# Third layer's matrix rows, weights and gathered rows loaded at other places in a four-layer graph network kernel

## The chip, the cores and the metric

The kernel runs on one core of a Trainium2 chip. The metric is the device time of one execution in microseconds (us), the median of the runs. Five engines work side by side, each with its own list of instructions: TensorE (PE, whose weight loads are listed as PEld), VectorE (DVE), ScalarE (ACT), GpSimd (POOL) and SyncE (SP). SP does no arithmetic; here it issues most transfers between HBM (the large memory outside the core) and SBUF (the memory on the core, 128 partitions). Engines meet through semaphores: a finished instruction or a landed transfer raises one, another engine waits for its value.

## The reference, cut to what matters

A graph has 3125 nodes with 64 features each and 53125 directed edges (`src`, `dst`), sorted by `dst`. Four layers follow each other, each as `x = x + layer(relu(layernorm(x)))`. Two of them matter here.

The second layer (L1 in the names) is an attention layer whose values are made of gathered source rows, eight harmonics per edge and a small network over 64 edge features:

```
tp   = (x_src[:, :, None] * edge_sh[:, None, :]).reshape(n_edges, 64 * 8)
f    = concatenate([x_src, tp]) * mlp(edge_inv)          # 576 numbers per edge
edge_v   = f.reshape(n_edges, 4, 144) * sqrt(relu(alpha))[:, :, None]
node_out = segment_sum(edge_v.reshape(n_edges, 576), dst, 3125)
return node_out @ W_out                                   # 576 x 64
```

The third layer (L2 in the names) is two graph convolutions with a batch normalization between them:

```
deg  = segment_sum(w, d);  dinv = where(deg > 0, rsqrt(deg), 0)
conv(x, W, b) = segment_sum((x @ W)[s] * (dinv[s] * w * dinv[d])[:, None], d) + b
h = relu(gamma * batchnorm(conv(x, W1, b1)) + beta);  return conv(h, W2, b2)
```

## The kernel before, in words

Nodes are padded to 3200 and held as 25 blocks of 128. Edges are held in 440 steps of 128 slots, four steps to a group (U = 4), 110 groups; two sets of buffers alternate (RING = 2). Each phase of a layer is a "Block": every engine gets its own list of instructions for it, and no engine starts the next Block before all have finished this one. Between layers `renew()` puts two barriers around the clearing of the semaphores.

**The value stage of the second layer** (`layer1_values`, lines 1607 to 1810). For each group SP issues, in this order: the gathered source rows R (line 1706, 128 KB, from a copy in HBM), the hidden rows g2 of the small network (line 1712, two transfers), and the one-hot matrices H (line 1716). Ahead of R it waits until POOL has used up the buffer two groups earlier (`s_x`), ahead of g2 until PE has (`s_k`), ahead of H until PE's segment sums have (`s_seg`). POOL then multiplies R with four head weights into xa (line 1643), with the first weight into the last 64 columns of xs (line 1647), makes one of the group's four wide products (line 1651), and scatters two columns of adjacency entries into a 3200 x 3200 matrix in HBM (line 1657). ACT makes the other three wide products (line 1688). PE multiplies g2 with the third weight matrix (line 1792), DVE multiplies that with xs into Y (line 1739, two steps at a time), PE sums Y by destination with H (line 1779), and DVE adds the sums to the accumulators `l1acc` (line 1730). The loop over groups runs in hardware, two groups to an iteration, the first iteration written out apart; for every group DVE reads four block numbers into registers.

**The output stage** (`layer1_output`, lines 1813 to 1902). DVE scales the accumulators, PE transposes them (line 1890) and multiplies them with W_out (lines 1901 and 1902), ACT copies between (lines 1873 and 1874), DVE adds to x (line 1863). SP issues only the two transfers of W_out (lines 1834 and 1835).

**The third layer** (`layer2`, lines 847 to 952). Eleven buffers A (HELD = 11) hold 128 matrix rows each, 1600 KB per buffer. A first Block `l2_start` does three things at once: SP issues the eleven loads of A (line 870); ACT issues four loads of the weights (line 876) and four of the bias and normalization rows (line 878), then takes the square root of the degrees (line 880), then waits until all eight of its loads have landed (line 881); DVE makes dinv (lines 888 to 894). The second Block `l2_norm` is the layer normalization on DVE (lines 195 to 203, 907 and 908), with one square root on ACT (line 913). The third, `matrix_product` (lines 955 to 1029), streams the 25 blocks of rows through PE (line 998), SP loading rows into freed buffers (line 977). After a batch normalization the second `matrix_product` runs over the rows in the reverse part of the order, the last eleven being still there.

Of the kernel before, what the change touches and what calls it, by code (L numbers as in the profile page):

```python
# [40 lines left out]
W = 4 * P  # L41
# [9 lines left out]
HELD = 11  # L51
CHUNKS = [(f, min(BANK, NP - f)) for f in range(0, NP, BANK)]
# [36 lines left out]
def apart(eng, sem):  # L89

    eng.sem_inc(sem, 1)


def bc(ap, shape):
    return ap.broadcast_to(shape)
# [30 lines left out]
def program(nc, a, out):  # L126
    with ExitStack() as ctx:
# [19 lines left out]
        c = Kernel(sb=sb, pb=pb, sem=sem, a=a, out=out, ctx=ctx)  # L147
# [18 lines left out]
        rows = nc.dram_tensor("rows", (NP, D), F32, kind="Internal").ap()  # L166
# [17 lines left out]
        c.table = nc.dram_tensor("table", (NP, 2 * D), F32, kind="Internal").ap()  # L184
        prepare(nc, c)
        renew()
        for layer in (layer0, layer1, layer2, layer3):
            layer(nc, c)
            renew()
# [657 lines left out]
def layer2(nc, c):  # L847


    sb, sem, a = c.sb, c.sem, c.a  # L850
    full = [P, BLOCKS, D]
    st = ExitStack()
    with st:
        A = [sb(f"l2A{j}", [P, NP], F32, st) for j in range(HELD)]
        h = sb("l2h", full, F32, st)
        dinv = sb("l2dinv", [P, BLOCKS], F32, st)
        t = Scratch(s=sb("l2s", [P, BLOCKS], F32, st), w=sb("l2w", full, F32, st))
        real = sb("l2real", [P, 1], F32, st)
        Wt = [sb(f"l2W{i}", [P, D], F32, st) for i in range(2)]
        row = sb("l2row", [P, 4, D], F32, st)  # L860
        sums = sb("l2sums", [P, D], F32, st)
        mean = sb("l2mean", [P, D], F32, st)
        s_in = sem("l2_in"); s_v = sem("l2_v"); s_q = sem("l2_q"); s_r = sem("l2_r")
        s_A = [sem(f"l2A{j}") for j in range(HELD)]
        rows_of = c.adj[0:NP * NP, :].rearrange("(b p d) a -> b p (d a)", p=P, d=NP)
        with nc.Block("l2_start") as block:
            @block.sync
            def _(sp):
                for j in range(HELD):
                    sp.dma_start(A[j][:], rows_of[j]).then_inc(s_A[j], 16)  # L870

            @block.scalar
            def _(act):
                for i in range(2):
                    for half in range(2):
                        act.dma_start(Wt[i][half * D:(half + 1) * D, :], a[f"l2_W{i + 1}"]).then_inc(s_in, 16)
                for i, k in enumerate(("l2_b1", "l2_gamma", "l2_beta", "l2_b2")):
                    act.dma_start(row[:, i, :], a[k].partition_broadcast(P)).then_inc(s_in, 16)
                act.wait_ge(s_q, 1)
                nc.scalar.activation(t.s[:], t.s[:], ACT.Sqrt).then_inc(s_r, 1)  # L880
                act.wait_ge(s_in, 16 * 8)

            @block.vector
            def _(dve):
                V = nc.vector
                v = Chain(dve, s_v)

                v.link(V.tensor_scalar(t.s[:], c.deg[:], 1.0, None, ALU.add))
                v.link(V.tensor_scalar(dinv[:], t.s[:], 0.0, None, ALU.is_gt))
                V.tensor_scalar(t.s[:], t.s[:], 1e-30, None, ALU.max).then_inc(s_q, 1)  # L890
                dve.wait_ge(s_r, 1)
                v.link(V.reciprocal(t.s[:], t.s[:]))
                v.link(V.tensor_tensor(dinv[:], dinv[:], t.s[:], ALU.mult))
                v.link(V.tensor_scalar(real[:], c.iota_p[:], float(N - (BLOCKS - 1) * P), None, ALU.is_lt))

        s_v = sem("l2n_v"); s_q = sem("l2n_q"); s_r = sem("l2n_r")
        with nc.Block("l2_norm") as block:
            @block.vector
            def _(dve):
                V = nc.vector  # L900
                v = Chain(dve, s_v)

                def root(ins):
                    ins.then_inc(s_q, 1)
                    dve.wait_ge(s_r, 1)
                layernorm_relu(v, V, root, c.x, h, t)
                v.link(V.tensor_tensor(h[:], h[:], bc(dinv[:].unsqueeze(2), full), ALU.mult))
                v.link(V.tensor_tensor(c.x[:], c.x[:], bc(row[:, 3:4, :], full), ALU.add))

            @block.scalar  # L910
            def _(act):
                act.wait_ge(s_q, 1)
                nc.scalar.activation(t.s[:], t.s[:], ACT.Sqrt).then_inc(s_r, 1)
# [41 lines left out]
def matrix_product(nc, c, name, conv, A, s_A, rows_of, h, Wt, dinv, dest, bias):  # L955

    sb, pb, sem = c.sb, c.pb, c.sem
# [4 lines left out]
    groups = [(b, min(4, BLOCKS - b)) for b in range(0, BLOCKS, 4)]  # L962
    with ExitStack() as st:
        oT = sb(name + "oT", [P, NP], F32, st)
# [4 lines left out]
        s_x = sem(name + "x")  # L969
# [355 lines left out]
MPAD = M1 + 1  # L1325


def layer1(nc, c):
# [7 lines left out]
    with st:  # L1336
# [50 lines left out]
        acc = sb("l1acc", [P, BLOCKS, MPAD], F32, st)  # L1387
        layer1_values(nc, c, val, L, WE, G, hidden, onehots, V3, acc)
        layer1_output(nc, c, acc)
# [217 lines left out]
def layer1_values(nc, c, val, A, WE, G, hidden, onehots, V3, acc):  # L1607
# [4 lines left out]
    with ExitStack() as st:  # L1612
# [87 lines left out]
        @block.sync  # L1700
        def _(sp):
            def groups(i):
                for h in range(RING):
                    g = i * RING + h
                    sp.wait_ge(s_x, g + 1)
                    sp.dma_start(R[h][:].rearrange("p u d -> p (u d)"), G[:, ds(g * (U * D), U * D)]
                                 ).then_inc(s_R[h], 16)
                    if not isinstance(i, int):
                        sp.wait_ge(s_k, (g - 1) * U)
                    rows = hidden[:, ds(g * W, W)].rearrange("f (a b e) -> f a b e", b=2, e=P)  # L1710
                    for b in range(2):
                        sp.dma_start(g2[h][b * D:(b + 1) * D, :, :], rows[:, :, b, :]).then_inc(s_g2[h], 16)
                    if not isinstance(i, int):
# [99 lines left out]
def layer1_output(nc, c, acc):  # L1813
# [5 lines left out]
    with ExitStack() as st:  # L1819
# [3 lines left out]
        aT = [sb(f"{name}aT{j}", [P, 5, P], F32, st) for j in range(2)]  # L1823
# [782 lines left out]
```

## Time and profile before

| | us |
|---|---|
| median of 3 runs | 4854.26 (4848.98 to 4855.87) |
| the profiled execution, its own time | 4850.53 |
| its span, first to last instruction | 4848.8 |
| PE busy in the span | 3445.1 (71%) |
| DVE busy | 3055.5 (63%) |
| POOL busy | 2861.1 (59%) |
| ACT busy | 1238.3 (26%) |

All times inside the kernel are counted from the start of the span. The value stage lies between about 3100 and 3913, the output stage between 3921 and 3977, the third layer between 3978 and 4210. The busy shares are means over stages with quite different limits, so they do not say what bounds any one of them. In the rows further down a bracket such as [1.05 <-POOL l1vxs L1647] says that the engine sat idle for 1.05 us before the instruction, and which event came last before it began; the second part is inferred.

### The profile page before, as it was taken

The numbers are of one execution on the slowest core, as the hardware profiler recorded it, in microseconds if no ns is written. First come the engines' busy times: TensorE is split into PE (matmuls) and PEld (weight loads), VectorE is DVE, ScalarE is ACT, GpSimd is POOL, SyncE is SP. The second block draws the span as 40 slices with busy tenths as digits, with TensorE's granted clock in tenths as the row PEclk, the third lists the DMA queues.
The fourth block names the chain that finished last, engine by engine and source line by source line (L and its number), as shares of the span: only waits on it lengthen the run. The fifth ranks groups of instructions, "written<-read, shape, count | busy, mean of one in ns | idle before, by whom it ended". The sixth has DMA issues, their size and how long they took to land. (4 is left out here: it accounts for less than half of the span.)

```text
span 4848.8 us, 96541 instructions
## 1 busy us (share of the span) xinstructions
PE 3445.1 (71%) x19496; PEld 2253.3 (46%) x19497; DVE 3055.5 (63%) x7800; ACT 1238.3 (26%) x4444; POOL 2861.1 (59%) x3308
## 2 busy tenths in 40 slices
PE   2333333999979599997846776499999976755666
PEld 1333322444437344444735565355555553355555
DVE  8777764666657566665753333688787842366665
ACT  0000002222321133222100000388888830011111
POOL 0677751677747377775657777266666610077773
PEclk9999999888879688887955555699999988877667
DMA  1332222676750155553056667122233226522222
GB/s 25 58 57 55 54 63 65 194 201 205 206 122 1 48 131 131 130 131 56 0 147 177 180 182 163 37 74 74 73 74 73 74 79 274 207 53 51 51 52 33
DMA packets 526487, 492.50 MB, mean 102 GB/s; under 512 B 241192, under 2 KB 415046, under 8 KB 521158
## 3 DMA queue, kind: packets, MB, share of 16 engines
q1 hardware_dynamic: 277430, 296.27, 21.3%
q0 software_dynamic: 84032, 88.67, 10.5%
q10 hardware_dynamic: 164944, 106.67, 7.6%
q8 instruction: 28, 0.46, 0.0%
q14 instruction: 53, 0.43, 0.0%
HBM read 350.30 MB, written 140.94 MB: 101 GB/s over the span
## 5 line engine op out<-in xcount | busy, mean ns | idle before, releaser
L1202 POOL DMA_INDIRECT l3aY<-rows,l3src x440 | 425.8, 968 | 462.2 <-POOLq L818 328.4
L1688 ACT ACTIVATE l1vxs<-l1vxa,l1val 128x64 f32<-128x64 f32 x2640 | 649.0, 396 | 129.9 <-POOL l1vxa L1643 123.9
L2039 POOL DMA_INDIRECT recS_dram<-rbuf,idx x416 | 417.3, 1003 | 277.4 <-DVE idx L2212 168.2
L603 POOL DMA_INDIRECT l0a0R<-table,recS x440 | 424.7, 965 | 210.8 <-issue 129.1
L603 POOL DMA_INDIRECT l0a1R<-table,recS x440 | 423.6, 963 | 210.5 <-issue 128.2
L1425 POOL DMA_INDIRECT l1aR<-rows,l1src x440 | 429.2, 975 | 184.6 <-issue 125.3
L1779 PE MATMUL l1vps_s<-l1vY,l1vH 128*128 128x291 f32 x1760 | 494.2, 422 | 0.9 <-DVE l1acc L1730 0.5
L1303 PE MATMUL l3aps_s<-l3aY,l3aH 128*128 128x193 f32 x880 | 257.7, 458 | 234.1 <-DVE l3aY L1241 234.1
L2288 PE MATMUL ps_sel<-C,HT 128*128 128x25 f32 x832 | 197.9, 391 | 309.6 <-DVE Cc L2181 309.6
L1739 DVE TENSOR_TENSOR l1vY<-l1vps_d,l1vxs 128x576 f32<-128x576 f32 x440 | 313.4, 753 | 132.6 <-POOL l1vxs L1647 74.2
L1779 PEld LDWEIGHTS l1vps_s<-l1vY,l1vH 128*128 128x128 f32 x1760 | 317.6, 190 | 162.1 <-issue 82.9
L1730 DVE TENSOR_TENSOR l1acc<-l1acc,l1vps_s 128x582 f32 x440 | 332.7, 756 | 35.0 <-PE l1vps_s L1779 3.9
L2288 PEld LDWEIGHTS ps_sel<-C,HT 128*128 128x128 f32 x832 | 185.2, 328 | 320.1 <-DVE Cc L2181 320.1
L1303 PEld LDWEIGHTS l3aps_s<-l3aY,l3aH 128*128 128x128 f32 x880 | 212.1, 267 | 246.9 <-DVE l3aH L1267 183.9
L1792 PE MATMUL l1vps_d<-l1V,l1vg 64*128 64x288 f32 x1760 | 275.1, 431 | 51.9 <-DVE l1vY L1739 51.1
L1643 POOL TENSOR_TENSOR l1vxa<-l1vR,l1L 128x72 f32<-128x72 f32 (+1 forms) x440 | 117.3, 295 | 301.6 <-DMA l1vR<-l_G 234.7
L358 POOL DMA_INDIRECT adj<-recS x220 | 220.9, 1004 | 66.8 <-issue 66.8
L1657 POOL DMA_INDIRECT adj<-l1vent,l1ventI x220 | 216.2, 983 | 60.2 <-issue 44.2
L1792 PEld LDWEIGHTS l1vps_d<-l1V,l1vg 64*128 64x128 f32 x1760 | 152.5, 187 | 167.2 <-DVE l1vY L1739 143.0
L1523 DVE TENSOR_TENSOR l1az<-l1aps_q,l1aR 128x256 f32<-128x256 f32 x110 | 46.7, 425 | 287.5 <-DMA l1aR<-rows,l1src 187.3
L1584 PEld LDWEIGHTS l1aps_l<-l1Wl,l1ascT 128*128 128x128 f32 x880 | 196.7, 329 | 27.3 <-DVE l1ascT L1529 27.2
L1584 PE MATMUL l1aps_l<-l1Wl,l1ascT 128*128 128x8 f32 x880 | 203.0, 360 | 0.0
(581 smaller groups left out, 7158.9 us busy)
## 6 DMA issues: line engine op xcount, KB each, us to landing
l2A<-adj SPq DMA_DIRECT2D x39, 1600.0 KB, 14.8
adj<-zeros SPq DMA_DIRECT2D x55, 732.0 KB
l1akk<-keys SPq DMA_DIRECT2D x110, 256.0 KB, 3.0
l_onehots<-l1aH ACTq DMA_DIRECT2D x110, 256.0 KB
l1vH<-l_onehots SPq DMA_DIRECT2D x110, 256.0 KB, 2.8
row<-in_src_by_tile SPq DMA_DIRECT2D x106, 256.0 KB
l0a0loc<-locS_dram SPq DMA_DIRECT2D x111, 128.0 KB
l0a1loc<-locS_dram SPq DMA_DIRECT2D x111, 128.0 KB
```

What stands on the lines that cost most here:

```text
L603: nc.gpsimd.indirect_dma_start(out=R[y][:, k, :], out_offset=None, in_=c.table, in_offset=bass.IndirectOffsetOnAxis(ap=c.recS[:, g * U + k ...
L1202: nc.gpsimd.indirect_dma_start(out=Y[y][:, k, D:2 * D], out_offset=None, in_=c.rows_flat, in_offset=bass.IndirectOffsetOnAxis(ap=src[:, g ...
L1303: last = T.matmul(ps_s[h][k // 2][:, k % 2, :], H[h][:, k, :], Y[y][:, k, :], start=True, stop=True)
L1425: nc.gpsimd.indirect_dma_start(out=R[y][:, k, :], out_offset=None, in_=c.rows_flat, in_offset=bass.IndirectOffsetOnAxis(ap=src[:, g * U + ...
L1584: last = T.matmul(ps_l[h][:, 2 * j:2 * (j + 1), :], scT[h][:, t_, j * P:(j + 1) * P], Wl[:, t_, :], start=(t_ == 0), stop=(t_ == 1))
L1688: last = A_.activation(view[:, s, :], xa[h][:, k, :], ACT.Copy, scale=val[:, ds(at + k, 1), 1 + s:2 + s].rearrange("p a f -> p (a f)"))
L1730: V.tensor_tensor(d, d, ps_s[j], ALU.add).then_inc(s_acc, 1)
L1739: V.tensor_tensor(Y[h][:, k, 0:F1].rearrange("p (t f) -> p t f", t=2), ps_d[k % 2], xs[h][:, k, :].rearrange("p (t f) -> p t f", t=2), ALU ...
L1779: last = T.matmul(ps_s[k % 2][:, j, :], H[h][:, k, :], Y[h][:, k, j * HALF_M:(j + 1) * HALF_M], start=True, stop=True)
L1792: last = T.matmul(ps_d[b][:, j, :], g2[h][b * D:(b + 1) * D, k // 2, :], V3[b * D:(b + 1) * D, j * HALF_F:(j + 1) * HALF_F], start=True, s ...
L2039: last = nc.gpsimd.indirect_dma_start(out=c.recS_dram, out_offset=bass.IndirectOffsetOnAxis(ap=idx[h][:, k:k + 1], axis=0), in_=rbuf[h][:, ...
L2288: last = T.matmul(ps_sel[h][:, k, :], HT[h][:, k * P:(k + 1) * P], C[:, h, k, :], start=True, stop=True)
```

## The change

Five things are done.

- In the value stage SP issues the gathered rows R of group g + 1 at the place where it issued those of group g; R of group 0 goes ahead of the loop, and the last iteration is written out apart, as the first one was. The buffers stay two.
- The accumulators `l1acc` are allocated around both layers instead of inside the second one.
- Nine of the eleven buffers A, and the third layer's weights and rows, are allocated ahead of the second layer's output stage, and their 9 + 8 loads are issued there by SP, behind W_out, with semaphores that the clearing between layers leaves alone.
- The Block `l2_start` is gone. Its DVE and ACT work on the degrees stands at the head of `l2_norm`, where SP issues the two loads that are left; DVE waits for the eight small loads only before line 908's addition.
- The two buffers that are left, the normalization's two work arrays and the transposed product `oT` lie in the accumulators' memory, which is free after the output stage; the output stage's `aT` lies in `recS`.

```diff
-        for layer in (layer0, layer1, layer2, layer3):
+        for layer in (layer0, layer1_and_2, layer3):
...
+def layer1_and_2(nc, c):
+    with ExitStack() as both:
+        acc = c.sb("l1acc", [P, BLOCKS, MPAD], F32, both)
+        layer1(nc, c, acc)
+        A = [c.sb(f"l2A{j}", [P, NP], F32, both) for j in range(AHEAD)]      # AHEAD = 9
...
+        layer1_output(nc, c, acc, A, Wt, row)
+        c.renew()
+        layer2(nc, c, A, Wt, row, acc[:].rearrange("p b f -> p (b f)"))
...
 # layer1_output, SP, behind the two loads of Wo
+            for i in range(2):
+                for half in range(2):
+                    sp.dma_start(Wt[i][half * D:(half + 1) * D, :], a[f"l2_W{i + 1}"]).then_inc(c.s_l2, 16)
+            for i, k in enumerate(("l2_b1", "l2_gamma", "l2_beta", "l2_b2")):
+                sp.dma_start(row[:, i, :], a[k].partition_broadcast(P)).then_inc(c.s_l2, 16)
+            for j in range(AHEAD):
+                sp.dma_start(A[j][:], adjacency_rows(c)[j]).then_inc(c.s_rows_held[j], 16)
...
 # layer2
-        with nc.Block("l2_start") as block:
...
-                for j in range(HELD):
+                for j in range(AHEAD, HELD):
                     sp.dma_start(A[j][:], rows_of[j]).then_inc(s_A[j], 16)
...
-                act.wait_ge(s_in, 16 * 8)
...
+                v.link(V.tensor_scalar(dinv[:], c.deg[:], 1.0, None, ALU.add))
+                v.link(V.tensor_scalar(sums[:, 0:BLOCKS], dinv[:], 0.0, None, ALU.is_gt))
+                root(V.tensor_scalar(t.s[:], dinv[:], 1e-30, None, ALU.max))
                 v.link(V.reciprocal(t.s[:], t.s[:]))
...
                 layernorm_relu(v, V, root, c.x, h, t)
                 v.link(V.tensor_tensor(h[:], h[:], bc(dinv[:].unsqueeze(2), full), ALU.mult))
+                dve.wait_ge(c.s_l2, 16 * 8)
                 v.link(V.tensor_tensor(c.x[:], c.x[:], bc(row[:, 3:4, :], full), ALU.add))
...
 # layer1_values, SP
+            def rows(g, h):
+                sp.wait_ge(s_x, g + 1)
+                apart(sp, c.s_apart)
+                sp.dma_start(R[h][:].rearrange("p u d -> p (u d)"), G[:, ds(g * (U * D), U * D)]).then_inc(s_R[h], 16)
...
-                    sp.wait_ge(s_x, g + 1)
-                    sp.dma_start(R[h][:].rearrange("p u d -> p (u d)"), G[:, ds(g * (U * D), U * D)]
-                                 ).then_inc(s_R[h], 16)
+                    if not (isinstance(i, int) and g + 1 == GROUPS):
+                        rows(g + 1, (h + 1) % RING)
...
+            rows(0, 0)
             groups(0)
-            with sp.Fori(1, ITERS) as i:
+            with sp.Fori(1, ITERS - 1) as i:
                 groups(i)
+            groups(ITERS - 1)
```

## Rows read from the trace of the kernel before

**Rows 1.** Windows by stage: length, busy us of each engine, granted clock, DMA share, GB/s.
```profile
3100.00:3910.00 810.00, 753.88 (x3543) 475.83 (x3544) 639.04 (x880) 673.44 (x2971) 510.10 (x880) 0.99 0.29 71
3910.00:3978.00 68.00, 65.64 (x434) 54.80 (x432) 28.53 (x60) 18.70 (x51) 0.00 (x0) 1.00 0.01 3
3978.00:4026.00 48.00, 0.00 (x0) 0.00 (x0) 15.63 (x17) 0.45 (x2) 0.00 (x0) 0.50 0.94 380
4026.00:4108.00 82.00, 80.85 (x450) 35.93 (x450) 5.34 (x25) 3.68 (x7) 0.00 (x0) 0.98 0.67 281
```

**Rows 2.** Timeline of the third layer's start: start us, length us, engine, line, [idle].
```profile
3978.56 0.18 DVE L888 TENSOR_SCALAR l2s<-deg 128x25 f32<-128x25 f32 x1 [1.55 <-PEq L144]
3983.10 0.47 ACTq L878 DMA_DIRECT2D l2row<-in_l_b  x1
3983.63 0.23 ACT L880 ACTIVATE l2s<-l2s 128x25 f32<-128x25 f32 x1 [8.70 <-issue]
3983.89 0.32 DVE L892 RECIPROCAL l2s<-l2s 128x25 f32<-128x25 f32 x1 [4.71 <-ACT l2s L880]
...
4010.34 1.82 DVE L195 TENSOR_REDUCE l2s<-x 128x25 f32<-128x1600 f32 x1 [25.73 <-PEq L866]
...
4018.45 0.32 DVE L201 RECIPROCAL l2s<-l2s 128x25 f32<-128x25 f32 x1 [0.29 <-ACT l2s L913]
...
4026.04 7.34 PE L998 MATMUL l2c0ps<-l2A,l2h 128*64 128x512 f32 x28 [49.29 <-PEq L897]
```

**Rows 3.** Landing times: four small loads of line 878, three alike of line 1066.
```profile
DMA to landing us min/median/max: 16.6/21.6/26.8
DMA to landing us min/median/max: 2.5/2.6/3.1
```

**Rows 4.** PE's waits in the first matrix product, 4030 to 4100: total, times, longest.
```profile
PEld l2c0ps L998 <- issue: 41.7, 151, 0.3
```

**Rows 5.** Waits in the value stage, 3120 to 3910: total us, times, longest.
```profile
POOL l1vxa L1643 <- DMA l1vR<-l_G: 151.9, 59, 9.4
...
DVE l1vY L1739 <- POOL l1vxs L1647: 74.2, 80, 1.1
```

**Rows 6.** Timeline of the value stage, some rows of one undisturbed stretch.
```profile
3504.43 0.62 POOL L1647 TENSOR_TENSOR l1vxs<-l1vR,l1L 128x256 f32<-128x256 f32 x1
...
3505.79 1.42 DVE L1739 TENSOR_TENSOR l1vY<-l1vps_d,l1vxs 128x576 f32<-128x576 f32 x2 [1.05 <-POOL l1vxs L1647]
...
3507.81 0.33 SPq L1706 DMA_DIRECT2D l1vR<-l_G  x1
...
3508.70 1.42 SPq L1712 DMA_DIRECT2D l1vg<-hidden  x2
3509.00 1.42 DVE L1739 TENSOR_TENSOR l1vY<-l1vps_d,l1vxs 128x576 f32<-128x576 f32 x2 [0.21 <-DVE l1acc L1730]
...
3510.47 1.07 POOL L1643 TENSOR_TENSOR l1vxa<-l1vR,l1L 128x40 f32<-128x40 f32 x4 [1.97 <-DMA l1vR<-l_G]
...
3512.78 1.42 DVE L1739 TENSOR_TENSOR l1vY<-l1vps_d,l1vxs 128x576 f32<-128x576 f32 x2 [0.79 <-POOL l1vxs L1647]
...
3517.59 0.79 PEld L1792 LDWEIGHTS l1vps_d<-l1V,l1vg 64*128 64x128 f32 x8 [0.39 <-DVE l1vY L1739]
```

**Rows 7.** Line 1739 in the value stage: ns min/median/max, first and last start.
```profile
L1739 DVE TENSOR_TENSOR l1vY<-l1vps_d,l1vxs x440: 747/757/759, 3120.1 to 3909.6; 128x576 f32<-128x576 f32 x147
```

**Rows 8.** Timeline of the value stage, disturbed places.
```profile
3747.26 1.06 POOL L1643 TENSOR_TENSOR l1vxa<-l1vR,l1L 128x40 f32<-128x40 f32 x4 [9.38 <-DMA l1vR<-l_G]
...
3750.58 0.76 DVE L1739 TENSOR_TENSOR l1vY<-l1vps_d,l1vxs 128x576 f32<-128x576 f32 x1 [2.34 <-ACT l1vxs L1688]
...
3752.49 0.76 DVE L1739 TENSOR_TENSOR l1vY<-l1vps_d,l1vxs 128x576 f32<-128x576 f32 x1 [1.15 <-ACT l1vxs L1688]
...
3896.11 0.76 DVE L1739 TENSOR_TENSOR l1vY<-l1vps_d,l1vxs 128x576 f32<-128x576 f32 x1 [1.82 <-ACT l1vxs L1688]
```

More of the change, by code:

```diff
@@ L184, in program @@
         c.table = nc.dram_tensor("table", (NP, 2 * D), F32, kind="Internal").ap()
+        c.renew = renew
+        c.s_rows_held = [nc.alloc_semaphore(f"adjacency_rows{j}") for j in range(HELD)]
+        c.s_l2 = nc.alloc_semaphore("l2_weights")
         prepare(nc, c)
         renew()
-        for layer in (layer0, layer1, layer2, layer3):
+        for layer in (layer0, layer1_and_2, layer3):
             layer(nc, c)
@@ L844, in _, with adjacency_rows, layer2 @@
             sp.wait_ge(s_o, 16)
-def layer2(nc, c):
+def adjacency_rows(c):
+    return c.adj[0:NP * NP, :].rearrange("(b p d) a -> b p (d a)", p=P, d=NP)
+def layer2(nc, c, A, Wt, row, spare):
     sb, sem, a = c.sb, c.sem, c.a
@@ L853, in layer2 @@
     with st:
-        A = [sb(f"l2A{j}", [P, NP], F32, st) for j in range(HELD)]
-        h = sb("l2h", full, F32, st)
+        h, w = [spare[:, n * BLOCKS * D:(n + 1) * BLOCKS * D].rearrange("p (b d) -> p b d", d=D) for n in range(2)]
+        c.turned = spare[:, 2 * BLOCKS * D:2 * BLOCKS * D + NP]
         dinv = sb("l2dinv", [P, BLOCKS], F32, st)
-        t = Scratch(s=sb("l2s", [P, BLOCKS], F32, st), w=sb("l2w", full, F32, st))
+        t = Scratch(s=sb("l2s", [P, BLOCKS], F32, st), w=w)
         real = sb("l2real", [P, 1], F32, st)
-        Wt = [sb(f"l2W{i}", [P, D], F32, st) for i in range(2)]
-        row = sb("l2row", [P, 4, D], F32, st)
         sums = sb("l2sums", [P, D], F32, st)
         mean = sb("l2mean", [P, D], F32, st)
-        s_in = sem("l2_in"); s_v = sem("l2_v"); s_q = sem("l2_q"); s_r = sem("l2_r")
-        s_A = [sem(f"l2A{j}") for j in range(HELD)]
-        rows_of = c.adj[0:NP * NP, :].rearrange("(b p d) a -> b p (d a)", p=P, d=NP)
-        with nc.Block("l2_start") as block:
+        s_A = c.s_rows_held
+        rows_of = adjacency_rows(c)
+        A = A + [spare[:, 2 * BLOCKS * D + (1 + n) * NP:2 * BLOCKS * D + (2 + n) * NP] for n in range(HELD - AHEAD)]
+        s_v = sem("l2n_v"); s_q = sem("l2n_q"); s_r = sem("l2n_r")
+        with nc.Block("l2_norm") as block:
             @block.sync
             def _(sp):
-                for j in range(HELD):
+                for j in range(AHEAD, HELD):
                     sp.dma_start(A[j][:], rows_of[j]).then_inc(s_A[j], 16)
[L872 to L880, printed above, removed]
-                act.wait_ge(s_in, 16 * 8)
             @block.vector
@@ L911, in _ @@
             def _(act):
-                act.wait_ge(s_q, 1)
-                nc.scalar.activation(t.s[:], t.s[:], ACT.Sqrt).then_inc(s_r, 1)
+                for n in range(2):
+                    act.wait_ge(s_q, n + 1)
+                    nc.scalar.activation(t.s[:], t.s[:], ACT.Sqrt).then_inc(s_r, 1)
         matrix_product(nc, c, "l2c0", 0, A, s_A, rows_of, h, Wt[0], dinv, h, row[:, 0, :])
@@ L963, in matrix_product @@
     with ExitStack() as st:
-        oT = sb(name + "oT", [P, NP], F32, st)
+        oT = c.turned
         ps = pb(name + "ps", [P, len(CHUNKS) * BANK], st)
@@ L1325, with layer1 @@
 MPAD = M1 + 1
-def layer1(nc, c):
+def layer1_and_2(nc, c):
[3 more added lines that the diff above has]
+        A = [c.sb(f"l2A{j}", [P, NP], F32, both) for j in range(AHEAD)]
+        Wt = [c.sb(f"l2W{i}", [P, D], F32, both) for i in range(2)]
+        row = c.sb("l2row", [P, 4, D], F32, both)
+        layer1_output(nc, c, acc, A, Wt, row)
+        c.renew()
+        layer2(nc, c, A, Wt, row, acc[:].rearrange("p b f -> p (b f)"))
+def layer1(nc, c, acc):
     sb, sem, a = c.sb, c.sem, c.a
@@ L1704, in groups @@
                     g = i * RING + h
[L1705 to L1708 removed]
+                    first = isinstance(i, int) and i == 0
+                    if not (isinstance(i, int) and g + 1 == GROUPS):
+                        rows(g + 1, (h + 1) % RING)
+                    if not first:
                         sp.wait_ge(s_k, (g - 1) * U)
[L1710 removed]
+                    slots = hidden[:, ds(g * W, W)].rearrange("f (a b e) -> f a b e", b=2, e=P)
                     for b in range(2):
[L1712 to L1713 removed]
+                        sp.dma_start(g2[h][b * D:(b + 1) * D, :, :], slots[:, :, b, :]).then_inc(s_g2[h], 16)
+                    if not first:
                         sp.wait_ge(s_seg, (g - 1) * U)
@@ L1822, in layer1_output @@
         Wo = sb(name + "Wo", [P, 5, D], F32, st)
-        aT = [sb(f"{name}aT{j}", [P, 5, P], F32, st) for j in range(2)]
+        spare = c.recS[:, 0:STEPS, :].bitcast(F32).rearrange("p s f -> p (s f)")
+        aT = [spare[:, j * 5 * P:(j + 1) * 5 * P].rearrange("p (n f) -> p n f", f=P) for j in range(2)]
         ps_t = [pb(f"{name}ps_t{j}", [P, 4, P], st) for j in range(2)]
```

23 lines of the change are left out of this document (6 added, 17 removed).

## The prediction

> **What bounds the kernel now.** I read the windows by stage first, then the timeline at each of the two places that the diff touches, then the waits there. The reader should see three stages with three different limits.
>
> The value stage is long (810 us) and dense: PE is busy for 754 of it, ACT for 673, DVE for 639 at full clock [rows 1]. The output stage is 68 us of PE with the transfer engines all but idle, share 0.01 [rows 1]. Then come 48 us without a single matmul, while the transfers run at a share of 0.94 and 380 GB/s, and then 82 us in which PE is busy for 81 [rows 1]. The hole of 48 us is the place to look at.
>
> It is tempting to read the hole as waiting for matrix rows, since transfers fill it. The timeline says otherwise. DVE makes the degrees at 3978.56, then sits idle for 4.71 us until ACT's square root, because ACT first issues eight small loads (8.70 us of issue ahead of line 880); and then it sits for 25.73 us until the next Block may begin at 4010.34 [rows 2]. What ends last in the first Block is ACT's wait at line 881: the last small load is issued at 3983.10 [rows 2], the slowest of its line takes 26.8 us [rows 3], which is 4009.9. Three like loads of line 1066, with no bulk beside them, take 2.5 to 3.1 us [rows 3]. So the small loads are slow because they share the transfer engines with eleven buffers of 1600 KB, and the normalization, which needs none of them until its last line, stands behind them. PE begins only when that normalization is over, at 4026.04 [rows 2]. The matrix rows themselves are waited for nowhere: in the first product PE's weight loads never wait longer than 0.3 us [rows 4].
>
> In the value stage the waits name POOL's line 1643 behind R for 151.9 us, and DVE's line 1739 behind POOL's line 1647 for 74.2 us in 80 waits [rows 5]. Only the second engine matters, as DVE is the one without reserve: its pairs start at 3505.79, 3509.00 and 3512.78, that is 3.21 and 3.78 us apart, with idle stretches of 0.21 inside a group and 0.79 or 1.05 at its head [rows 6]. The heads alternate between the last two values, as two groups make one turn of the hardware loop and DVE reads four block numbers into registers at each head. I take the 0.79 and 1.05 as the fixed cost of that, and not as a wait: POOL is a group ahead. The product at 3505.79 is named as waiting for POOL's instruction of 3504.43, which ended 0.74 us before it; but ACT's work behind POOL's lines takes six microseconds and more before DVE can use it, so that what POOL does at 3504.43 is for the head at 3512.78, and what it does at 3510.47, after 1.97 us of waiting for R, is for the one after that [rows 6]. The wait for R is mostly idle time of an engine with reserve.
>
> **The change, part by part.** I sum against the profiled execution, 4850.53 us (span 4848.8). The median of the runs, 4854.26, is 3.7 above it.
>
> *The first Block goes.* The head of the new normalization has the same six small DVE instructions and the same root. The root now finds ACT free: it costs 0.29 as the normalization's own root does, in place of 4.71 [rows 2], which is 4.42 less. And 25.73 becomes the distance between two chained instructions, under 0.05: 25.69 less. Together 30.1; the normalization would begin at 3980.2 and PE at 3995.9. ACT issues nothing any more.
>
> *What is late next.* The eight small loads are issued behind W_out in the output stage, more than 45 us ahead of their use. Nine buffers: 380 GB/s over 48 us [rows 1] is 18.2 MB, eleven buffers, so 4.4 us for each; nine need 39 us. SP issues them after some 5 us of small issues (half a microsecond each, as at 3983.10 [rows 2]), from about 3926, so that they have landed by about 3966, 11 us ahead of the stage's end. The two others start at 3978.5 and need 9 us, while PE comes to them no sooner than about 24 us after 3995.9 (82 us for 25 blocks is 3.3 each [rows 1]). The refills begin when the first pair of blocks is used up, as before, and PE meets the same eleven buffers filled; so the 82 us stay. PE comes from a break of 19 instead of 49 us; the clock was 0.50 in the break [rows 1], and I give nothing for a faster return.
>
> *The output stage with transfers beside it.* Its engines were busy with transfers at 0.01; now it has them at about 0.9. No row shows this stage so loaded. Below: no cost, as in the first product, where PE ran 81 of 82 us busy at a share of 0.67 [rows 1]. Above: the nearest price is that of a small load caught behind the bulk, 26.8 in place of 2.6, so 24.2 us [rows 3]. W_out, which the stage does need, is issued ahead of all of it on the same queue, so I take 0. The copies into other memory (`aT`, `oT`, the work arrays) are the same instructions.
>
> *R a group sooner.* From first to last start, 3120.1 to 3909.6 [rows 7], line 1739 takes 788.8 us to its last pair; 219 distances at the undisturbed mean of 3.56 (3.21 twice, 3.78, and 4.05 at the other head) are 779.6. So 9.2 us is all that this stage can lose to disturbances. Three places hold most of it: R lands late, POOL waits 9.38 us at 3747.26, and the head at 3750.58 has 2.34 in place of 1.05, the second product 1.15 in place of none; at 3896.11 it is 1.82 [rows 8]. Each time the group behind is slowed too, as PE falls behind. A lead of one more group, 7.1 us, on top of the one that absorbs late loads up to some 5 us now, covers them. The rest, under 1 us, is the stage's first groups, which wait for PE. I take 8; the bounds are 0 and 9.2.
>
> What the load is moved past: its new wait is for POOL's line 1647 one group later. At 3507.81, where R is issued, the instruction in question is the one of 3504.43, over at 3505.05 [rows 6]: 2.8 us to spare. Behind the wait stand the two g2 loads (3508.70) and H. The g2 issued there serves PE's weight load at 3517.59, so a POOL that came 2.8 us late would still leave it some 6 us [rows 6]. One more semaphore step on SP hides in SP's idle time.
>
> Sum: 4850.5 - 30.1 - 8.0 = 4812.4. The other runs of before lie 1.5 below to 5.3 above the profiled one, and part of that may be late R loads, which go; I put the median at 4813.
>
> **The rivals.**
>
> *Only the start pays.* If the disturbed groups have another cause that comes with R (g2 and H use the same queue), the 8 us stay: 4820 to 4824. For it: in a disturbed group PE is late as well. Against: R is the wait named first each time.
>
> *The rows come late.* If the nine loads made no headway in the output stage, 25 blocks at 4.4 us from 3978.5 would end at 4088, where PE could be done at about 4070: 17 of the 30 us are given back, 4830. For it: nothing but that no row has seen such loads in this stage. Against: a share of 0.01 leaves the engines free.
>
> *The output stage is starved of instructions, and the kernel is slower.* The stage is a list without loops, and the profile lists instruction transfers as DMA queues of their own. If they are caught behind the bulk as ACT's small loads were, each costs up to 26.8 - 2.6 = 24.2 us [rows 3]. One is survived (4837); from the second on the change loses: 4812.4 + 2 x 24.2 = 4861. Against: the first product is as straight a list, with bulk beside it, and PE waited at most 0.3 us [rows 4]. The Trainium skill, "Runtime: NRT & Kernel Launch", section "Instruction fetch mechanics", says that an engine fetches its next page of instructions over a DMA queue of its own while it executes the present one, and calls the cost mostly hidden; by that sentence the fetch has a page's run time in hand and this rival is void. What the page doesn't weigh is a queue beside it that is full. The first product's row is on its side.
>
> *The named waits are real.* If DVE did wait for POOL, all 74.2 us of [rows 5] would go with R sooner: 4850.5 - 30.1 - 74.2 = 4746. Against: the regular 0.79 and 1.05.
>
> **How the numbers follow.** Forecast 0.80; only the start 0.10; rows late, or another partial return, 0.04; starved 0.04; named waits real 0.02. The likeliest gives 4813. The range of 4806 to 4827 goes from both terms at their upper bounds against the lowest run (4849.0 - 30.1 - 9.2 is 4810, with a little for a return of PE's clock) to the start alone against the median (4824) with 3 us for the loaded output stage. Changes below 0.2% (9.7 us), which a measurement of this kernel could hardly tell from nothing, need most of the 30 us to come back: same 0.02, slower 0.03, faster 0.95.
>
> **What would show it.** The normalization's first instruction within 3 us of the output stage's end, no idle stretch above 1 us in it, PE starting some 19 us after that end with no wait beyond 0.3 us up to the last block. The output stage 56 us long as now, with transfers at about 0.9 in two thirds of it. In the value stage POOL's waits for R nearly gone, line 1739's heads still at 0.79 and 1.05, and the stage shorter by 8 and not by 70. Wrong would be: an output stage longer by more than 3 us, waits of PE in the first product, or disturbed heads left although R was there.

## The result, and the profile after

The changed kernel takes 4823.65 us (median of 4 runs, 4818.96 to 4827.21), the kernel before 4855.07 in the same session (4 runs): the ratio is 0.9943 with a 95% interval of 0.9929 to 0.9958. So it is faster, by 20 to 35 us; 41 were forecast. The time lies inside the range of 4806 to 4827, but also inside the 4820 to 4824 that the prediction gave to the rival "Only the start pays". The prediction gave two gains, 30.1 us at the third layer's start and 8.0 in the value stage. The first came to a tenth of a microsecond. The second did not come at all.

The two profiled executions (span 4848.8 before, 4825.5 after; the one of after is the slowest of its four runs), cut at the same events:

| stretch | before | after | difference |
|---|---|---|---|
| start to the first wide product of the value stage | 3120.1 | 3117.2 | -2.9 |
| first to last start of that product line (110 groups) | 789.5 | 791.2 | +1.7 |
| from there to the output stage | 11.8 | 14.7 | +2.9 |
| output stage | 55.4 | 55.4 | 0.0 |
| third layer | 234.8 | 204.6 | -30.2 |
| the rest | 637.2 | 642.4 | +5.2 |
| span | 4848.8 | 4825.5 | -23.3 |

The windows by stage of the changed kernel, with the columns of [rows 1]: length, busy us of PE, PEld, DVE, ACT and POOL, granted clock, DMA share, GB/s.

```profile
3098.00:3908.00 810.00, 754.21 (x3536) 475.39 (x3536) 638.19 (x879) 675.57 (x2971) 514.30 (x880) 0.99 0.31 71
3908.00:3979.00 71.00, 68.95 (x439) 57.14 (x439) 29.42 (x61) 18.70 (x51) 0.00 (x0) 0.98 0.52 213
3979.00:3998.00 19.00, 0.38 (x2) 0.32 (x4) 15.63 (x17) 0.45 (x2) 0.00 (x0) 0.55 0.46 173
3998.00:4080.00 82.00, 80.48 (x450) 35.50 (x446) 5.56 (x26) 3.68 (x7) 0.00 (x0) 0.98 0.67 281
```

The hole without matmuls is 19 us long in place of 48. The transfers that filled it now stand in the output stage (213 GB/s in the second line, 3 before), and that stage is as long as it was. Remember the first line's DMA share, 0.31 at the 71 GB/s that [rows 1] has at 0.29: it is the trace of what the prediction missed.

The third layer's start as a timeline (start, length, engine, line, idle time in brackets), which answers to [rows 2]; the line numbers are those of the changed kernel:

```profile
3980.24 0.18 DVE L888 TENSOR_SCALAR l2dinv<-deg 128x25 f32<-128x25 f32 x1 [1.55 <-PEq L145]
3981.14 0.32 DVE L891 RECIPROCAL l2s<-l2s 128x25 f32<-128x25 f32 x1 [0.29 <-ACT l2s L903]
3981.90 1.82 DVE L199 TENSOR_REDUCE l2s<-x 128x25 f32<-128x1600 f32 x1
3995.12 1.83 DVE L897 TENSOR_TENSOR x<-x,l2row 128x1600 f32<-128x1600 f32 x1
3997.62 7.34 PE L988 MATMUL l2c0ps<-l2A,l1acc 128*64 128x512 f32 x28 [19.19 <-PEq L874]
```

From the first row to PE's first matmul it is 17.4 us, and it was 47.5. The root costs DVE 0.29, the normalization follows it at once, and the addition at 3995.12 does not wait for the small loads. Four of those, the bias and normalization rows, are the first line of the next fence; the second line is the nine buffers (us from issue to landing, [rows 3] before):

```profile
DMA to landing us min/median/max: 2.7/3.0/5.3
DMA to landing us min/median/max: 8.9/22.9/35.6
```

And in the first product PE waits as little as in [rows 4]:

```profile
PEld l2c0ps L988 <- issue: 42.7, 153, 0.6
```

The value stage is the other half. Its waits (total, times, longest), for [rows 5]:

```profile
DVE l1vY L1747 <- ACT l1vxs L1689: 97.2, 106, 1.1
...
POOL l1vxa L1644 <- DMA l1vR<-l_G: 16.1, 5, 6.4
...
DVE l1acc L1738 <- PE l1vps_s L1787: 11.8, 12, 3.0
...
PE l1vps_s L1787 <- DMA l1vH<-l_onehots: 6.8, 4, 2.8
ACT l1ventI L1682 <- DMA adj<-l1vent,l1ventI: 6.6, 5, 4.2
```

POOL's wait for R has shrunk from 151.9 us to 16.1, as meant. Two lines are new, though: PE waits for the one-hot matrices H, and ACT waits for a scatter of its entries to land before it may overwrite them. The product line has not become shorter (791.2 us between its first and last start, [rows 7] has 789.5):

```profile
L1747 DVE TENSOR_TENSOR l1vY<-l1vps_d,l1vxs x440: 747/754/760, 3117.2 to 3908.4; 128x576 f32<-128x576 f32 x147
```

One disturbed place, for [rows 8]:

```profile
3891.59 3.89 PE L1787 MATMUL l1vps_s<-l1vY,l1vH 128*128 128x291 f32 x8 [2.82 <-DMA l1vH<-l_onehots]
...
3893.69 0.76 DVE L1738 TENSOR_TENSOR l1acc<-l1acc,l1vps_s 128x582 f32 x1 [3.01 <-PE l1vps_s L1787]
3893.98 0.20 ACT L1682 COPY l1ventI<-recS 128x4 int32 x1 [4.15 <-DMA adj<-l1vent,l1ventI]
...
3894.36 1.06 POOL L1644 TENSOR_TENSOR l1vxa<-l1vR,l1L 128x40 f32<-128x40 f32 x4 [6.42 <-DMA l1vR<-l_G]
```

Within three microseconds PE, ACT and POOL each end a wait for a transfer, and they are three different transfers: H, a scatter, R. This is not R coming late. For some microseconds everything comes late.

### The profile page after: what moved, and what is told of

The parts are those of the page before. It is cut to its first block and busy times, and to the rows that moved or that the text cites. A ratio compares the mean times of both kernels' runs of the same rounds, so it can differ in the third digit from the quotient of the medians.

```text
span 4825.5 us, 96619 instructions
## 1 busy us (share of the span) xinstructions
PE 3452.3 (72%) x19496; PEld 2259.9 (47%) x19497; DVE 3055.8 (63%) x7800; ACT 1242.3 (26%) x4444; POOL 2865.1 (59%) x3308
## 5 line engine op out<-in xcount | busy, mean ns | idle before, releaser
L1800 PEld LDWEIGHTS l1vps_d<-l1V,l1vg 64*128 64x128 f32 x1760 | 151.9, 186 | 159.8 <-DVE l1vY L1747 134.3
L122 PE MATMUL l1aps_q<-l1parts,l1aHT 128*128 x1320 | 145.8, 234 | 80.6 <-DVE l1aHT L1509 79.4
```

Source lines behind the costliest of these rows:

```text
L1800: last = T.matmul(ps_d[b][:, j, :], g2[h][b * D:(b + 1) * D, k // 2, :], V3[b * D:(b + 1) * D, j * HALF_F:(j + 1) * HALF_F], start=True, s ...
```

## The experiments

### First: the two parts alone, and what R's lead left uncovered

The first theory: at some moments all transfers stall, R is only the one whose reader stands first in the chain, and a lead for R alone uncovers the next one, H. Its rival: R's lead is worth its 8 us, and something else in the change takes them back.

**The start alone.** R is loaded as before, everything else is changed.

```diff
-                    if not (isinstance(i, int) and g + 1 == GROUPS):
-                        rows(g + 1, (h + 1) % RING)
+                    sp.wait_ge(s_x, g + 1)
+                    sp.dma_start(R[h][:].rearrange("p u d -> p (u d)"), G[:, ds(g * (U * D), U * D)]
+                                 ).then_inc(s_R[h], 16)
...
```

> The changed kernel with the value stage's R loaded where it was before; all of the third layer's start as changed. Theory A (the transfers stall as a whole at a few fixed groups of the value stage; R a group sooner only hands the loss on to H): 30 us below the kernel before, 4825, the same as the changed kernel within 2 us. Theory B (R sooner does gain its 8 us, and the profiled execution of the changed kernel was an unlucky one): the changed kernel's time plus 8, about 4832, and only 23 us below the kernel before.

Measured: 0.9932 (0.9919 to 0.9945), 4815.41 against 4851.32. The product line takes 783.7 us, POOL waits 148.1 for R. The gain of 23 us that the second theory expects would be 0.9953, outside the interval. The 36 us are also more than the first theory's 30, as this execution's product line is 5.8 us below the 789.5 of the kernel before, with R loaded at the same place.

**R a group sooner alone**, in the kernel before (the same diff the other way round).

> The kernel before with R a group sooner as the only edit. Theory A: within 3 us of the kernel before, value stage from first to last start of the products 789 us as before, PE waiting for H in the disturbed groups. Theory B: 8 us below the kernel before, 4847, products 780 us.

Measured: 1.0003 (0.9994 to 1.0013), 4852.12 against 4851.32; product line 792.2. Its waits for transfers in the value stage:

```profile
POOL l1vxa L1643 <- DMA l1vR<-l_G: 17.6, 6, 6.2
...
PE l1vps_s L1786 <- DMA l1vH<-l_onehots: 7.6, 3, 4.9
ACT l1ventI L1681 <- DMA adj<-l1vent,l1ventI: 6.5, 5, 3.9
```

So the part is worth nothing by itself (a gain of 8 us would be 0.9984), and the rival falls: nothing else in the change is there to take it back. The same two new waits stand in the rows.

**The nine buffers loaded later.** The small loads stay in the output stage; the nine row loads are issued with the other two, at the head of the normalization.

```diff
-                for j in range(AHEAD, HELD):
+                for j in range(HELD):
...
-            for j in range(AHEAD):
-                sp.dma_start(A[j][:], adjacency_rows(c)[j]).then_inc(c.s_rows_held[j], 16)
```

> The changed kernel, but only the eight small loads are issued in the output stage; all eleven row loads are issued at the start of the normalization. Theory A (the 30 us were the wait for small loads; the rows ahead of time only keep the rows from being late next): the normalization still begins at once and PE starts 19 us after the output stage, but then waits for rows; 25 loads at 4.4 us end 109 us after the normalization's start in place of PE's 92, so 17 to 21 us of the 30 come back: the changed kernel plus 17 to 21, about 4843. Theory C (the rows ahead are what pays): all 30 come back, 4855.

Measured: 0.9962 (0.9949 to 0.9975). From the end of the output stage to the first matmul behind the matrix product it takes 109.4 us, 93.6 in the changed kernel: 15.8 come back, a little less than the 17 to 21 expected. The stall is PE's, and spread over the blocks:

```profile
PE l2c0ps L975 <- DMA l2A<-adj: 11.6, 6, 2.1
PE l2c0ps L975 <- DMA l1acc<-adj: 2.1, 2, 1.9
```

About half of the 30 us is thus owed to the bulk being early; the other half is what the small loads bring by themselves. No run has the bulk early and the small loads late.

**The lead given to every transfer of a group.** H and g2 get four buffers in place of two and are loaded two groups sooner, behind the same waits.

```diff
-        H = [sb(f"{name}H{h}", [P, U, P], F32, st) for h in range(RING)]
-        g2 = [sb(f"{name}g2{h}", [P, U // 2, P], F32, st) for h in range(RING)]
+        H = [sb(f"{name}H{h}", [P, U, P], F32, st) for h in range(2 * RING)]
+        g2 = [sb(f"{name}g2{h}", [P, U // 2, P], F32, st) for h in range(2 * RING)]
...
+                    hidden_rows(g + 2, q)
...
+                    onehot_rows(g + 2, q)
...
```

> The changed kernel with four buffers in place of two for H and for g2, loaded two groups sooner behind the same waits. Theory A: H is what is late once R is not; with a lead of 14 us more no transfer is late, the products take 780 to 782 us from first to last start in place of 791, and the kernel is 8 to 11 us below the changed one, about 4814. Theory B: nothing was left to gain; the same as the changed kernel within 2 us.

Measured: 0.9925 (0.991 to 0.9941). The product line takes 781.0 us, 10 less than in the changed kernel. PE waits for no H. What is left of the waits for transfers:

```profile
POOL l1vxa L1644 <- DMA l1vR<-l_G: 22.7, 7, 7.2
ACT l1ventI L1682 <- DMA adj<-l1vent,l1ventI: 8.9, 6, 4.9
```

The stalls are still there, and cost next to nothing once all three loads have a lead. The first theory stands. (The whole time can't tell this kernel from the one with the start alone, as the two intervals overlap; the product line does.)

### Second: what stalls the transfers

The records of single packets show the stalls directly. In the value stage a packet of R, g2 or H mostly takes well under 0.1 us; 126 of them in the kernel before and 187 in the changed one take over 1.5 us, the longest 7.6 and 7.3. They lie together in short stretches (here all that begin within 12 us of the first), at almost the same groups in both kernels:

```
start of a stretch (us) and its long packets
before 3296: 4   3360: 4   3423: 7   3522: 13  3581: 7   3615: 14  3672: 26  3739: 17  3772: 6   3885: 11  3898: 17
after  3294: 4   3356: 18  3420: 24  3521: 11  3578: 20  3610: 3   3671: 27  3738: 18  3769: 10  3876: 24  3890: 26  3903: 2
```

Something tied to the data recurs, some 4.5 groups apart or a multiple of that. The adjacency entries lie by blocks of source nodes. With the reference's inputs a block takes 17 or 18 steps (the last one 7) and its last step has empty slots, 2 to 123 of its 128; behind the 25 blocks the last 12 of the 440 steps are empty altogether. An empty slot's adjacency entry is scattered, too, to a spare word behind the matrix. This stage scatters the third and fourth step of each group, and that singles out the stretches: counted from 0, the groups in which one of these steps has 25 or more empty slots are 25, 34, 43, 56, 65, 69, 78, 87, 91 and 107 to 109, and the scatters that POOL issued last before the stretches of the kernel before are those of groups 25, 34, 43, 57, 65, 70, 78, 87, 91, 107 and 108. Block ends with 2 to 7 empty slots (groups 8, 21 and 100) show no long packet; the one with 15 (group 106) can't be told from the empty steps behind it. Theories: the scatters do it; or the volume of H does; or the place of H in HBM, whose rows are 225280 bytes apart.

**No scatters in the value stage.** The matrix lacks the entries that this stage would have written.

```diff
-                    for k in range(2, U):
-                        nc.gpsimd.indirect_dma_start(
-                            out=c.adj, out_offset=bass.IndirectOffsetOnAxis(ap=entI[h][:, k:k + 1], axis=0),
-                            in_=ent[h][:, k:k + 1], in_offset=None).then_inc(s_sc[h], 16)
...
```

> The changed kernel without the value stage's scatters of adjacency entries (so the third layer's matrix lacks them); ACT's wait for the scatters goes with them. Theory S (the scatters are what the stage's other transfers stall on): no packet of R, g2 or H over 1.5 us in the value stage, no wait of PE for H, products 780 us from first to last start in place of 791. Theory M (the stalls come from the reads themselves, from where their rows lie): long packets at the same groups as in all runs so far, products 788 to 792 us.

Measured (one run, 4810.06 us): no packet of the three loads over 0.72 us, no engine waits for a transfer behind the first group, product line 781.7.

**H loaded for the first two groups only**, and used for all.

```diff
-                    sp.dma_start(H[h][:].rearrange("p u e -> p (u e)"), onehots[:, ds(g * W, W)]).then_inc(s_h[h], 16)
+                    if first:
+                        sp.dma_start(H[h][:].rearrange("p u e -> p (u e)"), onehots[:, ds(g * W, W)]).then_inc(s_h[h], 16)
...
-                            pe.wait_ge(s_h[h], (i + 1) * 16)
+                            pe.wait_ge(s_h[h], 16)
```

> The changed kernel with H loaded for the first two groups alone (the sums of all later groups use those one-hots); SP's waits stay. Theory A (H is what is late once R is not): PE waits for no H, products 780 to 784 us in place of 791, whether or not R and g2 still show long packets. Theory S: R and g2 still show long packets at some of the same groups. Theory M (H's own reads stall): no long packets left.

Measured (one run, 4797.05 us): the stretches stay, at the same groups, each 2.1 to 6.4 us long. Product line 780.3. H is not their cause; without it they are shorter than the 2.6 to 17.7 us of the changed kernel.

**H at another pitch.**

```diff
-    onehots = nc.dram_tensor("l1_onehots", (P, STEPS * P), F32, kind="Internal").ap()
+    onehots = nc.dram_tensor("l1_onehots", (P, STEPS * P + W), F32, kind="Internal").ap()
```

> The changed kernel with the rows of the one-hot matrices in HBM 2 KB further apart (227328 in place of 225280 bytes), nothing else. Theory M (the stalls come from where H's rows lie): the long packets move to other groups or go. Theory S: they stay within 3 us of the same places, 10 or more stretches between 3290 and 3905.

Measured (one run, 4804.31 us): the stretches stay, 11 of them at the same groups; product line 782.7. The place of H is not what makes the stalls. That this execution pays less for them (782.7, below every other run with R sooner, two buffers for H and H loaded throughout) may be the pitch or chance; one run can't tell.

**The changed kernel again**, on the chip of these three runs.

> The changed kernel as it is, for a narrower interval beside the kernel before. Theory A (R sooner is worth nothing, the start 30 us): 0.9935 to 0.9945 of the kernel before, 24 to 32 us. Theory B (R sooner is worth 8): 0.992, 38 us.

Measured: 0.9933 (0.9919 to 0.9946), 4808.85 against 4840.85, product line 786.7. PE waits 4.8 us for H, ACT 3.9 for scatters. The interval holds the values of both theories, so this time decides nothing; the product line, 6 us from the 780 that the second one needs, speaks for the first. How much of a stall is paid differs from one execution to the next: 791.2 and 786.7 are the same program.

### Third: which words the scatters write

In the kernel the spare word of lane p in step s is NP * NP + 128 s + p: the 128 lanes of a step write 128 neighbouring words of 4 bytes. One line lays them out the other way, p * 440 + s, so that the words of a step are 1760 bytes apart. The number and size of the writes stay. If neighbouring words are the cause, the stalls go; if the number of writes is, they stay.

```diff
-            nc.gpsimd.iota(spare[:], pattern=[[P, STEPS]], base=NP * NP, channel_multiplier=1,
+            nc.gpsimd.iota(spare[:], pattern=[[1, STEPS]], base=NP * NP, channel_multiplier=STEPS,
```

**In the changed kernel.**

> The changed kernel; the words behind the matrix that take the entries of empty or repeated slots lie 1760 bytes apart within a step in place of 4 (the same set of addresses, turned round). Theory P (a step at a block's end has many empty slots, whose 128 writes to neighbouring words are slow, and every transfer of the stage stalls behind them; the stalls come every 18 steps or a multiple, and a block has 17.6): no packet of R, g2 or H over 1.5 us in the value stage, no wait of PE for H, products 780 to 782 us, 5 to 10 us below the changed kernel, 0.9915 of the kernel before. Theory Q (any scatter can stall them, wherever it writes): long packets at the same groups, 0.9935.

**In the kernel with the start alone** (R loaded as before).

> The changed kernel with R loaded where it was before, and with the spread words. Theory P: without stalls R's place makes no difference; products 780 to 782 us although POOL waits some 150 us for R; the same as the spread kernel with R sooner within 2 us. Theory B (R's place matters by itself): 8 us above it.

**In the kernel before.**

> The kernel before with the spread words alone. Theory P: products 780 to 782 us in place of 789, 7 to 10 us below the kernel before, 0.998 to 0.9985 of it. Theory Q: the same as the kernel before.

Measured: 0.9913 (0.9897 to 0.9928), 0.9913 (0.99 to 0.9927) and 0.9985 (0.9973 to 0.9998), each against 4836.61; product lines 781.2, 781.1 and 780.7 us. No packet of the three loads takes over 0.73 us in any of them. (By the whole time only the kernel before is told apart from its own version with the words apart, and barely: 0.9998 is the upper end. The changed kernel's two intervals overlap; there the product lines and the packets tell.) The transfer view shows it without single packets. It cuts a window into 40 slices, each digit the DMA share in tenths, and lists the queues with packets, MB and share of the engines' time. First the kernel before (3122 to 3902), then the changed one (3120 to 3900), then the changed one with the words apart (3106 to 3884):

```profile
DMA  2222222232223223222232232322422323222224
q1 hardware_dynamic: 62013, 56.44, 28.3%
q0 software_dynamic: 6828, 0.12, 0.6%
```

```profile
DMA  2222222232234225222232252322522433222225
q1 hardware_dynamic: 61784, 56.14, 30.2%
q0 software_dynamic: 6880, 0.12, 0.6%
```

```profile
DMA  2222222222222222222222222222222222222221
q1 hardware_dynamic: 61920, 56.39, 25.5%
q0 software_dynamic: 6912, 0.12, 0.6%
```

The same 56 MB, in as many packets to 0.4%, take 28.3, 30.2 and 25.5% of the engines' time. The digits of 3, 4 and 5 are the stalls, and the last line has none. The queue q0, which makes the scatters, has a share of 0.6% throughout: the culprit costs nothing in its own row, and shows only in what the loads beside it pay. (The line changes the other half of the scatters, too, 110 in each of two earlier stages. There hardly any other transfer runs beside them, and they take as long as before to 2 us.)

With the stalls gone, R's place can be judged by itself. In the kernel with the start alone POOL's wait for R is back:

```profile
POOL l1vxa L1644 <- DMA l1vR<-l_G: 189.4, 58, 81.9
```

81.9 of it is the first group's. The other 107.5 stand beside 148.1 in the same kernel with the stalls and none with R sooner, and the product line is as long as with R sooner, 781.1 against 781.2. R a group sooner is worth nothing with the stalls and nothing without.

## Why the prediction was wrong in one term and right in the other

**The start: right, step by step.** 30.1 us were forecast, 30.2 came. The root at 0.29, the normalization right behind it, PE 17.4 us after the first instruction (15.7 forecast from the normalization's own start, 15.7 measured), PE's longest wait 0.6 (0.3 forecast). That the eleven buffers would be full in time held too; the run with the nine loads put back lost 15.8 us, where the prediction's rival "The rows come late" had 17.

**The small loads** had been late for moving beside the bulk, on a queue of their own: 16.6 to 26.8 us there [rows 3], 2.7 to 5.3 ahead of the bulk on its own queue, and 2.5 to 3.1 with no bulk at all. Whether the other queue or the place ahead of the bulk is what helped, no run separates. By the Trainium skill, "DMA: Bandwidth & Descriptors", section "Queues, rings and completion order", each transfer engine takes turns between the queues that have work for it, a packet at a time. The trace of the kernel before agrees with that: the eight small loads are 896 short packets, 56 for each of 16 engines, and start over 25.9 us (3983.0 to 4008.9), one in 0.46 us; a packet of the bulk takes 0.48. What a small load paid for its neighbour's packets is the difference of the rows, 14 to 24 us.

**The output stage loaded with transfers: right.** It is 55.4 us long in both profiles, with the transfers at 0.01 before and at 0.52 over its window after (0.93 from 3928.6 to 3966). No starving for instructions was seen: three packets of the instruction queue q8 fall into the stage in either profile, and take 1.0 to 1.1 us before and 0.9 to 1.1 after. The Trainium skill, "Runtime: NRT & Kernel Launch", section "Instruction fetch mechanics", calls the fetch mostly hidden; here it is hidden with 213 GB/s beside it.

**R a group sooner: wrong.** The step that failed is "A lead of one more group, 7.1 us, [...] covers them", and with it the reason given against the rival "Only the start pays": "R is the wait named first each time". The size of the loss was right for the profiled execution: 9.2 us above the undisturbed 779.6, where the three runs with the words apart give 8.3 to 8.8 less than the 789.5 of before. (The start alone, with R at the same place, lost only 2.6 against its version with the words apart.) The cause was wrong. R was named first because POOL, its reader, stands first in a group's chain, so that its wait hid those of the others. With R out of the way, PE waited for H and ACT for its scatter at the same moments, and the group was as late. That is the outcome of the rival "Only the start pays", to which 0.10 was given, and half of its mechanism: another cause comes with R and meets H as well, but it is POOL's scatters on a queue of their own, not the queue that R, g2 and H share. What the prediction could have read, and did not, is the transfer row of the kernel before in this window (above): its digits of 3 and 4 stand at the stretches of long packets, to a slice of 19.5 us, while SP issues the same bytes for every group.

**PE's clock, which stood in no term and in no rival.** The prediction noted that "the group behind is slowed too, as PE falls behind". Part of that is the granted clock. As windows, the kernel before, then the changed one:

```profile
3896.00:3900.00 4.00, 1.74 (x11) 0.80 (x9) 2.59 (x4) 4.00 (x20) 3.67 (x8) 0.99 0.89 21
3900.00:3903.00 3.00, 2.97 (x8) 2.11 (x7) 2.17 (x4) 3.00 (x15) 2.32 (x3) 0.50 0.34 40
```

```profile
3888.00:3892.00 4.00, 1.18 (x10) 0.62 (x7) 2.32 (x4) 1.83 (x9) 0.00 (x0) 1.00 0.83 109
3892.00:3895.00 3.00, 3.00 (x8) 1.90 (x6) 0.76 (x1) 0.30 (x2) 0.64 (x3) 0.50 0.52 58
```

PE had waited, 2.27 us for a product in the one and 2.82 for H in the other, and then ran at 0.50, the lower of its two levels (1.2 GHz). Its eight matmuls of the segment sums took 3.77 and 3.89 us there, and 2.23 at full clock. The products of the kernel before and of the changed one have two such falls each, the repetition has one; R alone has two and the nine buffers later one, in each of these two runs one of them longer. The start alone (783.7) and all runs of 780.3 to 782.7 have none. At some 1.6 us for a fall they are about 3 of the 8 to 10 us that the stalls cost in the profiles of before and after, and a part of why the same program pays more in one execution than in another.

**"The named waits are real": refuted,** as forecast. 151.9 us of POOL's wait for R went down to 16.1 and no gain came; the regular heads of 0.78 and 1.05 stand in every undisturbed group of the changed kernel as well.

**A term that was not in the sum.** Behind the last product the value stage's tail is 2.9 us longer in the profile of after: PE waits 1.56 for the last group's H, and its last sixteen sums then take 6.25 us (granted clock 0.51 from 3909 to 3912) where before they take 4.98 with a wait of 0.53 among them. That is the same stall at another place. The 2.9 us that the changed kernel is ahead at the first wide product are not the change's either: its repetition gets there at 3106.0, 11 us sooner still. The other 5.2 us of "the rest" are not the change's. The instructions there are the same, and in the last stretch of the kernel the granted clock differs. Before, then after, as windows:

```profile
4812.00:4830.00 18.00, 17.12 (x133) 14.95 (x132) 11.79 (x24) 6.74 (x13) 0.00 (x0) 0.95 0.09 19
4830.00:4848.70 18.70, 15.72 (x98) 14.35 (x96) 3.12 (x10) 3.35 (x9) 0.00 (x0) 0.68 0.13 27
```

```profile
4783.00:4801.00 18.00, 17.39 (x94) 14.68 (x93) 9.04 (x17) 4.82 (x9) 0.00 (x0) 0.69 0.04 8
4801.00:4825.00 24.00, 21.38 (x137) 19.29 (x135) 5.96 (x17) 5.60 (x12) 0.00 (x0) 0.71 0.14 29
```

In the first 18 us PE gets through 133 matmuls at a clock of 0.95, and through 94 at 0.69. Up to about 4803 the fourth layer runs 28 to 29 us ahead of the kernel before, and all that it loses it loses behind that. This, and how much of the stalls is paid, differ between executions, and are as large as the gap between the repetition's 0.9933 and the first comparison's 0.9943, whose intervals overlap. The start alone gave 0.9932; its 30 us of 4851 are 0.9938.

**What stays open.** Whether R sooner does harm: its product lines took 791.2, 786.7, 792.2 and 791.3 us (782.7 with H at the other pitch), those with R as before 789.5 and 783.7, which is too few of each. Why the kernel with R sooner shows more long packets of H (137 against 77 in the profiled executions) than the one before. SP's order and the moment of POOL's scatters shift against each other, which may be it, but no run moved the one without the other. Nor does any run show what in the memory makes neighbouring words slow.

## What to carry to other kernels

Before you price a lead for a transfer that is late, look at all the transfers of the same moment: if others with the same steady work run long there too, the named wait is a symptom, and hiding it uncovers the next. Then ask what the stalls are tied to (here the data's blocks), and change that. One line that spread unused words took the stalls out of this kernel; the changed kernel with it has the lowest ratio of all, 0.9913, and the one with the start alone has the same (the intervals overlap those without it, 0.9932 and 0.9933).

The other lesson is the start's: a stage that waited for small loads beside bulk was mended by issuing them ahead of it on the same queue, in a stage whose transfer engines were idle; and of such a gain a part (here half) may be owed to the bulk being early as well.

## What the runs showed of the hardware that was not expected

- A scatter whose 4-byte words lie next to each other slows the packets of the loads' queue: up to 7.6 us for one of them, where half take no more than 0.03 to 0.08 us by their size. With the words 1760 bytes apart no packet took over 0.73 us, at the same number of writes. Between the profiles with and without, that comes to 2.6 us of the product line (R as before, 783.7 to 781.1), 8.8 (the kernel before, 789.5 to 780.7) and 10.0 (the changed one, 791.2 to 781.2), and in the times to 0.15% of the kernel before (0.02 to 0.27%).
- Its own queue shows nothing of it: 0.6% of the transfer engines' time with the stalls and without.
- Nine loads of 1600 KB, landing from 3937.5 to 3969.1 beside the output stage, did not lengthen it by a tenth of a microsecond.
- A wait of PE that a late load causes was followed by a granted clock of 0.50 in some places: eight matmuls took 3.77 to 3.91 us in place of 2.23, so that the stall cost more than the wait.
